# One wait for each pair, and 13 gathers in a row, on GpSimd

## What was changed

The four waits of a pair for the freed slot, one ahead of each block, become one, for the last block of the pair that held the slot. The increment of a semaphore that nobody waits for (`settle`) stands once in a pair instead of four times. The gathers, their order and the semaphores that they raise for TensorE stay.

```diff
             def gather_all(n, s):
                 def slot(k, u, end):
+
                     pool.wait_ge(s.rec[u], turns(s, k, u, U, 16, last))
+                    if type(k) is not int or k >= U:
+                        if n == 0:
+                            pool.wait_ge(s.sum, nth(k - U, NB))
+                        else:
+                            pool.wait_ge(s.m, nth(k - U, NB))
+                    settle(pool)
                     for b, (t0, t1) in enumerate(BLK):
-                        if type(k) is not int or k >= U:
-                            if n == 0:
-                                pool.wait_ge(s.sum, nth(k - U, b + 1))
-                            else:
-                                pool.wait_ge(s.m, nth(k - U, b + 1))
-                        settle(pool)
                         for t in range(t0, t1):
                             pool.indirect_dma_start(
```

## The computation

```python
# layer 0: attention
m = xl[src] + xr[dst] + edge_attr @ We
logits = leaky_relu(m, 0.2) @ att
ex = exp(logits - segment_max(logits, dst)[dst])
alpha = ex / (segment_sum(ex, dst)[dst] + 1e-16)
out = segment_sum(xl[src] * alpha[:, None], dst)
# layer 1: messages
em = concatenate([x[src], x[dst]]) @ msg_w + msg_b
em = relu(layer_norm(em) * msg_g + msg_beta) * edge_weights[:, None]
messages = segment_sum(em, dst) / (counts + 1e-8)
```

## Where the time went without the edit

| | |
|---|---|
| median of 3 runs | 3360.96 us (3354.96 to 3361.26) |
| the profiled execution | 3348.15 us, span 3346.2 us |
| TensorE busy, matmul | 1850.0 us (55%) |
| GpSimd busy | 1675.9 us (50%) |
| VectorE busy | 1565.6 us (47%) |
| ScalarE busy | 950.1 us (28%) |
| gathers (L649) | 1664, 1603.4 us busy, 964 ns each |
| chain that ended last | issue 32%, PE 27%, unknown 20%, DVE 10%, ACT 6%, DMA 2%, POOL 1% |

### Its profile

How to read it: one execution, slowest core, us unless ns; L and a number is a source line. 1 busy time by engine, 2 the same in 40 slices (tenths; PEclk the granted TensorE clock), 3 DMA queues, 4 the chain that set the end, 5 groups by cost and what they waited for, 6 DMA issues and landing times.

```text
span 3346.2 us, 44194 instructions
## 1 busy us (share of the span) xinstructions
PE 1850.0 (55%) x9871; PEld 1334.3 (40%) x9934; DVE 1565.6 (47%) x4902; ACT 950.1 (28%) x3613; POOL 1675.9 (50%) x1711
## 2 busy tenths in 40 slices
PE   3256666777766766665255455554545454455461
PEld 2144444555545544544133333333333333333351
DVE  8234444444444444466244444444444444444478
ACT  1023333333333323332122232223222222222230
POOL 3455666666666656601645544544554454445422
PEclk9678888888888888876566666666666676666676
DMA  6523333333333333323222222222222222222211
GB/s 146 159 61 71 73 72 78 72 73 73 74 72 72 73 70 72 72 57 98 56 54 63 59 56 54 64 58 53 60 62 55 55 64 58 54 55 63 59 52 39
DMA packets 213672, 228.61 MB, mean 68 GB/s; under 512 B 102953, under 2 KB 160204, under 8 KB 213551
## 3 DMA queue, kind: packets, MB, share of 16 engines
q0 software_dynamic: 53248, 109.16, 17.2%
q1 hardware_dynamic: 152454, 110.34, 11.9%
q10 hardware_dynamic: 7914, 8.49, 0.9%
HBM read 194.60 MB, written 33.24 MB: 68 GB/s over the span
## 4 chain that ended last, share of the span: by engine, by line
issue 32%; PE 27%; another core or an unknown queue 20%; DVE 10%; ACT 6%; DMA 2%; SPq 1%; ACTq 1%; POOL 1%; DVEq 0%; POOLq 0%
PE psum L816 5%; PE psum L834 5%; PE psum L821 4%; PE psum L755 4%; ACT room L963 3%; PE psum L722 2%; PE psum L727 2%; PE psum L737 2%; DVE room L1450 2%; ACT room L954 1%; DVE room L1426 1%; PE psum L745 1%; PE psum L685 1%; ACT room L1013 1%
## 5 line engine op out<-in xcount | busy, mean ns | idle before, releaser
L649 POOL DMA_INDIRECT room<-src_table,rec x1664 | 1603.4, 964 | 1535.8 <-DMA rec<-rec_rows 643.7
L1436 DVE TENSOR_TENSOR room<-psum,msg_g 128x384 f32<-128x384 f32 (+1 forms) x256 | 150.6, 588 | 910.5 <-remote 718.4
L1013 ACT ACTIVATE room<-psum 128x128 f32<-128x128 f32 x832 | 219.3, 275 | 1164.0 <-DVE room L1436 696.1
L755 PE MATMUL psum<-room 128*125 128x128 f32 x1664 | 289.9, 321 | 356.0 <-ACT room L963 291.4
L834 PE MATMUL psum<-room 128*125 128x128 f32 x1664 | 343.3, 347 | 244.7 <-issue 223.4
L816 PE MATMUL psum<-room,ident 128*128 128x384 f32 (+1 forms) x512 | 307.5, 682 | 300.1 <-issue 224.8
L1274 DVE TENSOR_TENSOR room<-psum,room 128x384 f32<-128x384 f32 (+1 forms) x256 | 151.2, 591 | 671.1 <-ACT room L945 480.4
L821 PE MATMUL psum<-room 125*128 125x128 bf16 x2496 | 278.6, 255 | 294.9 <-issue 291.3
L834 PEld LDWEIGHTS psum<-room 128*125 128x125 f32 x1664 | 290.3, 249 | 292.7 <-issue 288.0
L755 PEld LDWEIGHTS psum<-room 128*125 128x125 f32 x1664 | 243.6, 221 | 396.9 <-ACT room L963 321.0
L821 PEld LDWEIGHTS psum<-room 125*128 125x128 bf16 x2496 | 212.4, 116 | 469.4 <-issue 451.0
(11 more groups left out here) (176 smaller groups left out, 2141.1 us busy)
## 6 DMA issues: line engine op xcount, KB each, us to landing
room<-dst_perm SPq DMA_DIRECT2D x128, 406.2 KB
room<-src_table,rec POOLq DMA_INDIRECT x1664
room<-dst_table SPq DMA_DIRECT2D x128, 62.5 KB
src_table<-room SPq DMA_DIRECT2D x24, 224.0 KB
dst_table<-room SPq DMA_DIRECT2D x24, 224.0 KB
st_in<-state SPq DMA_DIRECT2D x64, 64.0 KB
state<-st_out SPq DMA_DIRECT2D x64, 64.0 KB
st_in<-state SPq DMA_DIRECT2D x64, 62.5 KB
```

The lines of the kernel that those rows point to most:

```text
L649: pool.indirect_dma_start(out=xg[:, u, t * P:(t + 1) * P], out_offset=None, in_=src_table[n][:, :], in_offset=bass.IndirectOffsetOnAxis(ap ...
L755: i = nc.tensor.matmul(sum_bank[u % 2][0:W, 0:D], prob[:, c, t - t0, 0:W], xg[:, u, t * P:(t + 1) * P], start=(t == 0), stop=(t == T - 1), ...
L1013: i = nc.scalar.activation(sq[:, j * P:(j + 1) * P], msg_bank[b][:, j * P:(j + 1) * P], ACT.Square, accum_out=var_e[:, c, j:j + 1])
```

## Timing with the edit

New time over old: 1.061, so slower.

The kernel became slower: 3564.81 us, median of 4 runs (3539.61 to 3591.84), against 3358.56 us (3354.96 to 3361.26) beside it. The ratio is 1.061, 95% interval 1.053 to 1.068. The profiled execution was the longest of the four, 3591.84 us with a span of 3589.9 us, 243.7 us more than the profiled one of before (span 3346.2 us).

A forecast was written before the change was run, and what follows sets the result against it. The prediction named no bounding engine, only that GpSimd does not bound the kernel. Its terms, 64 x 0 for the attention layer plus 64 x 0 for the message layer, gave about 3358 us, range 3330 to 3380.

The forecast's parts named there:

- The one pause is about 4.0 us and still fits in a pair of 20.43 us: Attention layer: GpSimd would pause once a pair, 20.4 - 16.4 = about 4.0 us, leaving the pair's time unchanged.
- TensorE's seven blocks at 7/4 of an old pair, 35.8 us: Attention layer: block 3's sums of pair k - 4 stand 35.8 us ahead of pair k's message, against 16.4 us of gathers.
- GpSimd does not bound the kernel, since TensorE's transposes lost 3.5 us to gathers: Whole run: TensorE's transposes of gathered rows lost only 3.5 us, so gathers arrive early and GpSimd is not the bound.
- Waits and increments inside a run cost nothing: Attention layer: block 3 starts after the same 0.30 us as any gather, so its wait and increment are free.
- In the message layer nothing moves: Message layer: the 8.35 us index wait already covers the removed waits, so the change is 64 x 0.
- The pauses come from the way GpSimd waits, and losing one gains up to 2 us a pair: Attention layer: losing one of two pauses might give up to 64 x 2 us, or 13 us; faster had chance 0.28.
- An unbroken run could delay other engines by 0.3 us a pair: Attention layer: later, unbroken gathers might delay transfers or engines, 64 x 0.3 = 19 us, giving 3380 us; slower had chance 0.22.

## Looking back

### Why the prediction was wrong

The main cause of the slowdown: while GpSimd issues a run of gathers, TensorE is held up, in that its results reach the other engines late, and the change joined two runs, of 7 and 6 gathers, into one of 13, behind which GpSimd waits for all that TensorE and its partners then have to catch up on. In the attention layer the one pause of a pair is 9.1 us long, where two of 2.3 us stood before. A pair takes 25.2 us for 20.6, and 64 pairs make 64 x 4.6 = 294 us; the layer as a whole, some of whose pairs run in and out, took 273.5 us longer. With the single wait kept and a memset of 2.17 us put in the middle of the 13 gathers, the kernel took 3330.65 us, where the changed kernel took 3564.81, and its attention layer 1266.5 us, where the layer took 1257.2 before the change and 1530.7 after: the break between the gathers is what was lost.

- **The one pause is about 4.0 us and still fits in a pair of 20.43 us: this step failed.** The prediction took 16.4 us of gathers off the old pair and called the rest the new pause, as if TensorE kept its pace. It took TensorE's seven blocks at 7/4 of an old pair, 35.8 us, in the same way. But the old pace rested on the two breaks. In the run of 13 gathers (921.08 to 937.69 us) TensorE delivered two of the four sums; the other two came 3.4 and 7.0 us after its end. Pace and pause are one loop: GpSimd waits for TensorE's last sum, and TensorE for the end of GpSimd's run.
- **GpSimd does not bound the kernel, since TensorE's transposes lost 3.5 us to gathers: the number holds (3.3 us after), the conclusion doesn't.** It looked only at gathered rows that arrive late. TensorE isn't waiting for rows: a transpose whose signal came 10.9 us late read rows whose last recorded landing was 25 us before it started. It is held up by gathers for another pair. With memsets of much the same length in place of the gathers, a pair took 15.7 us.
- **Waits and increments inside a run cost nothing: held.** With the increments put back and the single wait kept, the kernel took 3576.54 us, no faster than the changed kernel. With two waits to a pair, one of them was met on arrival, and 13 gathers ran through it without a gap.
- **In the message layer nothing moves: nearly held.** GpSimd waits 8 to 9 us for its indices there, as before. The layer took 1513.2 us for 1534.4, and 1506 to 1521 us in five other kernels with the changed message layer. Only one trace of the kernel before stands against these, and why it gains isn't shown.
- **The pauses come from the way GpSimd waits, and losing one gains up to 2 us a pair: wrong in sign.** The pauses that the trace gave no engine for were TensorE's time to deliver. With two waits to a pair, so that runs of 7 and 6 come back in part, the kernel took 3365.90 us.
- **An unbroken run could delay other engines by 0.3 us a pair: the right mechanism, named as the way to a slower end, sized at a fifteenth** of the 4.6 us that a pair lost.

The old trace held three signs of it. ScalarE, which reads TensorE's transposes, waited 3.60 and 3.55 us for "remote" and started at 911.07 and 921.99 us, inside GpSimd's two pauses of that pair. And once the last attention gather had ended (1428.2 us), the last pairs closed 13.3, 12.0, 7.1 and 7.0 us apart, not 20.6, though they also lack the next pairs' preparation. And the message layer ran 13 gathers in a row even then: a pair there took 24.4 us (1534.4 / 63), with a pause of 8.35 us before the one that was looked at. ScalarE's two starts and VectorE's closing writes in the timeline of the kernel before:

```profile
911.07 0.49 ACT L945 ACTIVATE room<-psum 128x384 f32<-128x384 f32 x1 [3.60 <-remote]
...
921.99 0.49 ACT L945 ACTIVATE room<-psum 128x384 f32<-128x384 f32 x1 [3.55 <-remote]
...
1431.84 0.35 DVE L1314 SCALAR_TENSOR_TENSOR st_out<-st_in,eshift,part 125x129 f32<-125x129 f32 x1
...
1445.12 0.35 DVE L1314 SCALAR_TENSOR_TENSOR st_out<-st_in,eshift,part 125x129 f32<-125x129 f32 x1
...
1457.10 0.35 DVE L1314 SCALAR_TENSOR_TENSOR st_out<-st_in,eshift,part 125x129 f32<-125x129 f32 x1
...
1464.20 0.35 DVE L1314 SCALAR_TENSOR_TENSOR st_out<-st_in,eshift,part 125x129 f32<-125x129 f32 x1
```

What in a gather holds TensorE up stays open, and so does whether its work or only its signals come late. It isn't the bytes: with a quarter of the rows in each gather the kernel took 3661.32 us. It isn't a fetch of instructions either: the trace of the changed kernel has no packet of the two instruction queues between 514 and 1647 us. The issue of the gathers, their descriptors and the number of their packets are left, and weren't told apart.

### What to carry to other kernels

A pause of an engine that seems idle may be the time in which another one delivers: before waits are merged, look at what is delivered in the pauses, and whether the engine that waits is the one that holds its partner up. Where TensorE's consumers start long after its recorded end, compare with the rise of the semaphore; if the lag ends as another engine's run ends, try breaking that run up, even with idle work. A budget taken from the old period holds only if no engine's pace depends on the breaks that the change takes out.

### What the runs showed of the hardware

- Runs of GpSimd's indirect gathers hold TensorE up: a matmul's semaphore rose 10.9 us after its recorded end in the pair shown, and within 0.02 us, in all 407 recorded cases from 600 to 1000 us, when memsets stood in the gathers' place. The Trainium skill, in SBUF — State Buffer, section "SBUF: two separate sides", says: "A DMA cannot be slowed by a compute op, and vice versa." By that rule the gathers' transfers would leave TensorE's pace alone; here a pair took 25.2 us beside gathers and 15.7 beside memsets. The measurement decides for the time; whether the transfers or GpSimd's part of a gather does it, and in SBUF or elsewhere, isn't shown.
- After the long idle time TensorE is slower too: six matmuls of the same form took 1.64 us at 939.48 and 0.92 us at 925.34. The granted clock was 0.50 from 939 to 941 us (1.2 GHz) and 1.00 from 925 to 927 us (2.4 GHz), and no matmul is recorded between 928.48 and 939.48. In 600 to 1300 us it was 0.77, against 0.84 before. The three groups of matmuls from 939.48 on took 3.7 us by their rows, and like groups at the full clock (920.13, 920.62, 925.34) 2.1 us: by this estimate some 1.6 us of that pause is the clock's, itself a consequence of the idle time. The kernel before had a slow stretch in each pair as well (1.62 us for six such matmuls at 902.47).
- A gather that starts during VectorE's conversion of 1,664 numbers (923.26, 1.08 us) took 1.57 us in place of 0.94. Before, the one that began 0.05 us ahead of it took 1.25 us (907.24): it happens once in a pair there too, and explains nothing of the loss.
